# First layer of a two-layer decoder: new orders of the engines' pieces and of the PSUM banks, a straight GpSimd program, added waits

## The edit

In the first layer the order of the pieces of TensorE, ScalarE, VectorE and GpSimd within a half step, their offsets, and the order and numbers of the PSUM banks are others. GpSimd's first layer is written out instead of looped. The two steps of the link chain of `cosine_norms` are split: the second wait stands in `cosines` now. `wait_here` has one element for each kind of statistics. Waits are added in both layers, as the diff shows. Of the orders of ScalarE, VectorE and TensorE the diff gives only the new one, whole; the old ones stand in the kernel above.

```diff
--- before.py
+++ after.py
@@ -171,7 +171,14 @@
     def __call__(self, engine, s, instruction):
         self.n = self.n % self.per_sequence + 1
         instruction.then_inc(self.sem, 1)
-        engine.wait_ge(self.sem, s.times(self.per_sequence, self.n))
+        self.wait(engine, s, self.n)
+
+    def last(self, instruction):
+        self.n = self.n % self.per_sequence + 1
+        instruction.then_inc(self.sem, 1)
+
+    def wait(self, engine, s, n):
+        engine.wait_ge(self.sem, s.times(self.per_sequence, n))
 
 
 def staged(piece):
@@ ...
-        wait_here, pool_waits = sb("wait_here", 1, 1), sb("pool_waits", 1, 2 * UNROLL)
+        wait_here, pool_waits = sb("wait_here", 1, 4), sb("pool_waits", 1, 2 * UNROLL)
...
@@ -419,11 +426,11 @@
 
 
         SETUP = BankUse([0] * BANKS, ["wvT", "wtT", "b1T"], 1)
-        A_ORDER = [(0, "xT", 1), (4, "O1", -1), (2, "vT", -2), (0, "qk0", 1), (4, "S10", 0), (2, "S11", 0),
-                   (3, "D", -2), (7, "Y", -1), (1, "cT", 0), (5, "v0", 0), (1, "tT", 0), (6, "C", -5), (7, "qk2", 1),
-                   (5, "P00", 0), (4, "P01", 0), (6, "qk3", 1), (1, "tnr", -1), (2, "O0", 0), (3, "qk1", 1), (1, "v1", 0),
-                   (3, "tn", 0), (4, "P10", 0), (5, "P11", 0), (2, "x1T", -1), (0, "L", -3), (6, "S00", 1), (1, "S01", 1),
-                   (3, "x2T", -2)]
+        A_ORDER = [(2, "cT", 0), (0, "P01", -1), (7, "P00", -1), (6, "P11", -1), (4, "S00", 0), (1, "S01", 0),
+                   (7, "qk2", 0), (0, "O0", -1), (6, "x1T", -2), (3, "O1", -1), (7, "S10", 0), (6, "S11", 0),
+                   (0, "vT", -2), (2, "C", -5), (5, "v1", 0), (4, "D", -2), (0, "qk0", 1), (3, "x2T", -3),
+                   (2, "Y", -1), (5, "xT", 2), (1, "L", -3), (3, "qk3", 1), (2, "tT", 0), (0, "qk1", 1), (4, "v0", 0),
+                   (1, "tnr", -1), (6, "P10", 0), (3, "tn", 0)]
         AQ = Skewed(SETUP.after, A_ORDER, 2, -5)
 
         F0_ORDER = ["T0", "T1"]
@@ -677,20 +684,20 @@
             x1_norm_of_v, a_keep, a_normalise_probs = staged(x1_norm_of_v), staged(a_keep), staged(a_normalise_probs)
 
             def a_half(h):
-                a_biases(h(0))
-                a_normalise_probs(h(0), 0, 0)
-                x1_norm_of_v(h(-2))
-                a_normalise_probs(h(0), 0, 1)
-                a_rsqrt(h(-1), FRONT)
-                a_normalise_probs(h(0), 1, 0)
-                a_rsqrt(h(-1), MIDDLE)
-                a_normalise_probs(h(0), 1, 1)
-                a_rsqrt(h(-2), BACK)
                 a_keep(h(-2))
-                ctx_norm(h(0))
+                a_normalise_probs(h(1), 1, 0)
+                a_rsqrt(h(0), FRONT)
+                a_normalise_probs(h(1), 0, 1)
+                a_normalise_probs(h(1), 1, 1)
+                a_rsqrt(h(0), MIDDLE)
+                ctx_norm(h(1))
+                a_rsqrt(h(-1), BACK)
                 a_spread_rows(h(-5))
-
-            AQ.run(pool, a_half)
+                a_biases(h(2))
+                a_normalise_probs(h(2), 0, 0)
+                x1_norm_of_v(h(0))
+
+            AQ.run_straight(pool, a_half)
 
             pool.wait_ge(null_n2_ready, 1)
             nc.gpsimd.tensor_tensor(null_rn[:], null_n2[:], minus_half[0:2 * HEADS, 0:1], ALU.pow).then_inc(null_rn_ready, 1)
@@ -720,6 +727,10 @@
 
                 at = NORMS[w]
                 n = "kq".index(w)
+                if w == "q":
+                    pool.wait_ge(r_norm_ready["k"], s.times(1, 1))
+                elif s.start > 0:
+                    pool.wait_ge(r_norm_ready["q"], s.times(1))
                 pool.wait_ge(r_guess_ready, s.times(2, n + 1))
                 nc.gpsimd.tensor_tensor(r_error[:], norm2[:, at], r_norm[:, at], ALU.mult).then_inc(r_error_ready, 1)
                 pool.wait_ge(r_error_ready, s.times(6, 3 * n + 1))
@@ -912,7 +923,8 @@
                 copy(AQ, "v0", s, v[:, s.parity, 0:BANK], lambda b: b[:, :])
 
             def ctx_side(s):
-
+                if s.start >= UNROLL:
+                    read(act, AQ, "D", Seq(s.start - UNROLL, s.reg))
                 b, at = read(act, AQ, "tT", s), slice(s.parity * T, (s.parity + 1) * T)
                 nc.scalar.activation(tT[:, at], b[0:XH, 0:T], ACT.Identity, bias=c_bt[:, 0:1])
                 drained(AQ, "tT", nc.scalar.activation(tT2[:, at], b[0:XH, 0:T], ACT.Square, bias=c_bt[:, 0:1]))
@@ -945,26 +957,26 @@
             route_exp = staged(route_exp)
 
             def a_half(h):
...
+                x1_turned(h(-4))
+                a_o_copy(h(-3))
+                a_exps(h(-2), 0, 0)
+                x1_side(h(-4))
+                a_exps(h(-2), 1, 0)
+                a_exps(h(-2), 0, 1)
+                x2_turned(h(-5))
+                a_qk_copy(h(-1), 0)
+                a_exps(h(-2), 1, 1)
+                ctx_side(h(-2))
+                a_qk_copy(h(-1), 3)
+                a_qk_copy(h(-1), 1)
+                a_v_copy(h(-2))
+                a_p_copy(h(-2), 1)
+                ctx_norm_row(h(-3))
+                a_ctx_turned(h(-1))
+                a_p_copy(h(-2), 0)
+                a_x_turned(h(0))
+                route_exp(h(-5))
+                a_qk_copy(h(-1), 2)
 
             act.wait_ge(c_weights, 16 * 8)
             AQ.run(act, a_half)
@@ -1172,6 +1184,8 @@
                 copy(AQ, "v1", s, v[:, s.parity, BANK:2 * BANK], lambda b: b[:, :])
 
             def ctx_norm2(s):
+                if s.start > 0:
+                    dve.wait_ge(t_norm_ready, s.times(1))
                 copy(AQ, "tn", s, t_norm2[:, 0:1], lambda b: b[:, 0:1])
 
             def ctx_norm_columns(s):
@@ -1207,10 +1221,11 @@
                 taken(dve, AQ, "tnr", s)
                 links_cos(dve, s, nc.vector.tensor_scalar(cosine[:, 0, :], t_norm_row[:, s.parity, :], v_norm[:, 0:1], 1e-8,
                                                           ALU.mult, ALU.max))
-                links_cos(dve, s, nc.vector.reciprocal(cosine[:, 0, :], cosine[:, 0, :]))
+                links_cos.last(nc.vector.reciprocal(cosine[:, 0, :], cosine[:, 0, :]))
 
             def cosines(s):
 
+                links_cos.wait(dve, s, 2)
                 b = read(dve, AQ, "D", s)
                 drained(AQ, "D", nc.vector.tensor_tensor(cosine[:, 0, :], b[:, 0:T], cosine[:, 0, :], ALU.mult))
                 taken(dve, AQ, "D", s)
@@ -1251,6 +1266,8 @@
 
                 if step == 0:
                     taken(dve, AQ, "L", s)
+                    if s.start > 0:
+                        dve.wait_ge(a_chosen, s.times(SOFTMAX + CHOOSING))
                     nc.vector.memset(dve_waits[:], 0.0)
                 else:
                     dve.wait_ge(a_chosen, s.times(SOFTMAX + CHOOSING, step))
@@ -1298,46 +1315,46 @@
             a_choose, a_list_rows = staged(a_choose), staged(a_list_rows)
 
             def a_half(h):
...
+                a_v_copy(h(0))
+                a_inverse(h(0), 1, 0)
+                a_choose(h(-4), 7)
+                cosine_norms(h(-2))
+                a_choose(h(-4), 8)
+                a_project(h(-1))
+                a_inverse(h(0), 0, 1)
+                a_route_logits(h(-3))
+                a_choose(h(-4), 9)
+                cosines(h(-2))
+                a_inverse(h(0), 1, 1)
+                a_choose(h(-4), 10)
+                y_norm(h(-1))
+                ctx_norm2(h(0))
+                a_choose(h(-4), 11)
+                a_p_copy(h(0), 0)
+                a_choose(h(-4), 12)
+                a_list_rows(h(-5), 1)
+                a_p_copy(h(0), 1)
+                a_choose(h(-3), 0)
+                a_list_rows(h(-5), 2)
+                a_choose(h(-3), 1)
+                x1_norm(h(-1))
+                a_choose(h(-3), 2)
+                a_maxima(h(1), 0, 0)
+                a_choose(h(-3), 3)
+                a_maxima(h(1), 0, 1)
+                a_o_copy(h(0))
+                x2_norm(h(-2))
+                a_list_rows(h(-5), 3)
+                a_maxima(h(1), 1, 0)
+                a_list_rows(h(-5), 4)
+                a_inverse(h(1), 0, 0)
+                a_choose(h(-3), 4)
+                a_maxima(h(1), 1, 1)
+                a_choose(h(-3), 5)
+                a_list_rows(h(-4), 0)
+                ctx_norm_columns(h(0))
+                a_choose(h(-3), 6)
+                x1_norm2(h(-1))
 
 
             dve.wait_ge(consts_ready, 1)
@@ -1470,6 +1487,8 @@
                 copy(DQ, "v1", s, v[:, s.parity, BANK:2 * BANK], lambda b: b[:, :])
 
             def x_values(s):
+                if s.start >= UNROLL:
+                    read(dve, DQ, "XO", Seq(s.start - UNROLL, s.reg))
                 b = read(dve, DQ, "vx", s)
                 first = x_vw[:, s.parity, 0, 0, 0:XHD]
                 windows = bass.AP(tensor=first.tensor, offset=first.offset, ap=[list(first.ap[0]), [4 * 32, 4], [32 + XHD, 4], [1, XHD]])
@@ -1491,6 +1510,7 @@
 
             def null_products(s):
 
+                dve.wait_ge(r_norm_ready["q"], s.times(1, 1))
                 b = read(dve, DQ, "N", s)
                 drained(DQ, "N", nc.vector.tensor_tensor(
```

(75 more changed lines are left out.)

## The program it belongs to

```python
# attention: 16 heads of 64
q, k, v = x @ w_q, x @ w_k, x @ w_v              # split into heads
attn = softmax(einsum('bnqd,bnkd->bnqk', q, k) * 64 ** -0.5)
y = einsum('bnqk,bnkd->bnqd', attn, v) @ w_proj + b_proj + x
x = layernorm(x + layernorm(y) * ln_gamma + ln_beta)
# cosine similarities with the context (128 x 128 per sequence)
v, t = x @ Wv.T + bv, ctx @ Wt.T + bt
x = layernorm(x + v @ t.T / maximum(norm(v)[:, None] * norm(t)[None, :], 1e-8))
# experts: top 2 of 8, capacity 256 per expert
probs = softmax(x @ Wg); vals, idx = top_k(probs, 2)
x = layernorm(x + sum_of_chosen(gelu(x @ W1[e] + b1[e]) @ W2[e] + b2[e]))
```

## Where the time went without the edit

| what | us |
|---|---|
| time, median of 3 | 2012.96 |
| profiled execution, its own time | 2012.22 |
| span of its profile | 2010.5 |
| TensorE (PE) busy | 1647.2 (82%) |
| VectorE (DVE) busy | 1500.6 (75%) |
| ScalarE (ACT) busy | 1261.0 (63%) |
| GpSimd (POOL) busy | 1127.8 (56%) |

### Its profile

How to read it: one execution, slowest core, us unless ns; L and a number is a source line. 1 busy time by engine, 2 the same in 40 slices (tenths; PEclk the granted TensorE clock), 3 DMA queues, 4 the chain that set the end, 5 groups by cost and what they waited for, 6 DMA issues and landing times.

```text
span 2010.5 us, 48362 instructions
## 1 busy us (share of the span) xinstructions
PE 1647.2 (82%) x13589; PEld 1260.5 (63%) x13590; DVE 1500.6 (75%) x4709; ACT 1261.0 (63%) x4793; POOL 1127.8 (56%) x2242
## 2 busy tenths in 40 slices
PE   3899999999983768888888888888888888488980
PEld 3777777777773735656666666566666666366660
DVE  1578888888886247888888888888888877566667
ACT  2576776666761347878877788788778787322220
POOL 3356666666664054566665666666656544256661
PEclk9999999999996879899999899999999988599995
DMA  4500000000001140000000000000000000011114
GB/s 136 122 10 14 15 15 15 14 12 14 15 12 34 39 144 8 13 10 16 14 9 14 11 13 14 9 14 14 9 14 13 11 8 4 23 45 48 50 45 126
DMA packets 76617, 58.58 MB, mean 29 GB/s; under 512 B 20928, under 2 KB 68192, under 8 KB 76256
## 3 DMA queue, kind: packets, MB, share of 16 engines
q1 hardware_dynamic: 55280, 33.11, 6.1%
q0 software_dynamic: 8448, 17.35, 3.7%
q10 hardware_dynamic: 12784, 6.94, 1.2%
HBM read 35.83 MB, written 19.44 MB: 27 GB/s over the span
## 4 chain that ended last, share of the span: by engine, by line
PE 21%; DVE 15%; POOL 12%; issue 7%; ACT 6%; DMA 1%; POOLq 0%; DVEq 0%; ACTq 0%; SPq 0%
PE bank L1850 7%; POOL probs L749 5%; PE bank L2071 4%; ACT probs L998 4%; PE bank L2271 3%; PE bank L2259 3%; PE bank L2119 2%; DVE neg_top L1510 2%; DVE pT L1140 2%; POOL d_rstd L703 2%; DVE probs L1502 2%; DVE norm L1457 2%; DVE qkT L1140 2%; POOL a_wq L737 1%; POOL a_wv L737 1%
## 5 line engine op out<-in xcount | busy, mean ns | idle before, releaser
L998 ACT ACTIVATE probs<-probs,neg_top 128x130 f32<-128x130 f32 (+1 forms) x1024 | 397.1, 393 | 31.7 <-DVE neg_top L1523 21.6
L1850 PE MATMUL bank<-ident,probs 128*128 128x128 f32 x1624 | 266.8, 296 | 128.0 <-POOL probs L749 52.6
L1850 PEld LDWEIGHTS bank<-ident,probs 128*128 128x128 f32 x1624 | 199.1, 151 | 192.7 <-issue 78.0
L998 ACT ACTIVATION_READ_ACCUMULATOR probs<-probs,neg_top 128x1 f32 x1024 | 195.5, 191 | 0.0
L1140 DVE COPY pT<-bank 128x512 f32<-128x512 f32 (+2 forms) x272 | 154.9, 570 | 48.0 <-PE bank L1850 47.9
L653 POOL TENSOR_TENSOR probs<-probs,inv_sum 128x512 f32<-128x512 f32 x128 | 132.8, 1038 | 83.4 <-DVE inv_sum L1166 83.4
L891 ACT ACTIVATE probs<-bank,neg_top 128x128 f32<-128x128 f32 x512 | 178.4, 367 | 0.4 <-DVE neg_top L1157 0.4
L2071 PE MATMUL bank<-d_wkv,xT 128*128 128x512 f32 x256 | 167.8, 744 | 1.5 <-ACT xT L878 1.5
L749 POOL TENSOR_TENSOR probs<-probs,inv_sum 128x512 f32<-128x512 f32 x128 | 130.5, 1037 | 42.6 <-DVE inv_sum L1535 42.6
L878 ACT ACTIVATE pT<-bank 128x512 f32<-128x512 f32 x192 | 114.9, 598 | 60.9 <-PE bank L1850 60.9
L1157 DVE TENSOR_REDUCE neg_top<-bank 128x4 f32<-128x512 f32 x128 | 86.3, 677 | 79.8 <-PE bank L1911 79.7
(11 more groups left out here) (352 smaller groups left out, 5073.1 us busy)
## 6 DMA issues: line engine op xcount, KB each, us to landing
f_w<-in_L_ffn_W SPq DMA_DIRECT2D x32, 256.0 KB, 5.2
probs<-lists SPq DMA_DIRECT2D x72, 64.5 KB, 1.8
f_w<-results_of ACTq DMA_DIRECT2D x16, 256.0 KB, 3.9
ctx_in<-in_ctx SPq DMA_DIRECT2D x64, 48.0 KB, 1.8
xin<-in_x SPq DMA_DIRECT2D x32, 64.0 KB, 1.8
rows_in<-t_b SPq DMA_DIRECT2D x1, 2048.0 KB, 12.9
xin<-X SPq DMA_DIRECT2D x32, 64.0 KB, 1.9
t_b<-in_L_ffn_b SPq DMA_DIRECT2D x1, 2048.0 KB, 10.3
```

The costliest lines, as they stand in the source:

```text
L998: done = nc.scalar.activation(probs[:, unit % 2, k, first:], sims[:, unit % 2, k, first:], ACT.Exp, bias=neg_top[:, unit, k:k + 1], accum_ ...
L1850: return nc.tensor.transpose(out, src, ident[0:k, 0:k])
```

## A guess before measuring

The prediction took TensorE to bound the first layer, where the change acts, with only its gaps able to shrink. It summed 2013 - 13 (gaps closed) + 2 (second layer's added waits) = 2002 us, range 1985 to 2016 us.

## On the chip

Change in run time: -1.6%.

The kernel after takes 1980.63 us (median of 4, 1979.92 to 1983.84) against 2013.06 us of the kernel before (median of 4), so 32.4 us less: ratio 0.9841, 95% interval 0.9824 to 0.9858. The profiled execution took 1979.92 us, its span is 1978.1 us.

The account below looks back on a forecast made before the run.

Parts of the forecast that it names:

- added waits in the second layer: Waits in the second layer's VectorE and GpSimd programs: most long satisfied, 2 us allowed as added time.
- longer distances in the new order: First layer, TensorE: more pieces between group 0's turned probabilities and outputs, and between x1's turn and use; 13 us gained.
- The share of 40%: First layer, TensorE's gaps: the new order closes about 40% of 32 us, that is 13 us.
- That gaps are the ceiling: Steady first layer: busy time stays, only TensorE's gaps (5.8 to 6.4 us in 100) can shrink; at most 31 to 34 us.
- up to 9 us more: First layer's 512 products with a_wq, 293 ns against 275 with a_wk: may hide this much waiting inside busy time.
- The straight program brings nothing by itself.: GpSimd's first layer written out: no gain by itself, since GpSimd's longest wait is for VectorE.
- Filling and draining, 0 us: Filling and draining the pipeline follow the chain of one sequence, which stays as long: 0 us.
- The strongest way to slower: Two in-order engines block each other; that and added waits cost 0.2 us per sequence in each layer: 2026 us; slower 0.17.

## Review

### Why the prediction was wrong

The kernel became 32.4 us faster, from 2013.06 to 1980.63 us; 2002 us with a range from 1985 us was forecast. The direction was right, and so was the place of the gain, TensorE's gaps in the first layer. Two terms of the sum were mis-sized: the share of these gaps that would be closed, taken as 40% of 32 us, that is 13 us, where about 80% closed; and the price of the added waits in the second layer, taken as +2 us, where the layer became 6.5 us shorter. What closes the gaps was also read otherwise than the runs show it: as longer distances in the new order, where one bank number and one earlier wait do most of it.

**The main cause** is that TensorE, which bounds the first layer, no longer waits there. It was busy 94.2 and 93.6 us of 100 and is busy 100.00 of 100; a sequence takes 17.02 us instead of 17.84 us. The 31 steps from the first to the last product of the projection of attention's outputs are 22.5 us shorter in all: the first step is 2.7 us longer, since the fourth sequence's x, which is loaded behind the expert weights, now lets TensorE stand for 10.10 us instead of 7.36 us; the last two, where the pipeline drains, are 4.3 us shorter; the 28 between them bring 20.8 us.

**The share of 40%.** TensorE had two gaps in each sequence, of 0.50 and 0.54 us, and the prediction took it that a longer distance shortens them by part. They are separate and have each their own cause. The gap of 0.54 us came from bank 2: the product vT (the cross step's values, transposed) and the attention scores behind it shared it, so the scores waited until ScalarE had read vT. With vT alone moved to bank 3 in the kernel before, 0.54 us became 0 and the time 1998.07 us against 2011.54 us. The gap of 0.50 us came from VectorE, whose copy of the transposed probabilities (pT) was late: with the second wait of the cosine chain alone moved one piece down, the gap shrank by about 0.22 us, a sequence takes 17.62 us and the time is 2002.87 us against 2012.32 us (9.5 us by the medians; in the profiles the experts start 6.9 us sooner). The two, together with the other added waits, in the old orders of all engines, gave 1984.94 us against 2012.32 us, 27.4 of the 32.4 us, at 17.11 us per sequence with a gap of 0.22 to 0.29 us left. So most of the gain does not need the new order of the pieces. The new order closes that last gap, but its products take longer, so it saves only 0.09 us per sequence more. With GpSimd's part looped, as it is in that kernel, the new order measured 1985.90 us: with GpSimd alike in both, it brought nothing that can be told from the old order with the two cures. In the new order both cures are contained: vT (bank 0) and those scores (bank 6) are apart, and the chain is split. Whether the new order would close the gaps without them was not run.

**That gaps are the ceiling** held: the gaps were 1.04 us per sequence and 0.82 us came back. The rest went into products: those with a_wq take 299 ns on average where they took 293 ns, those with a_wv 613 ns where they took 594 ns. The "up to 9 us more" that the prediction saw hidden in the products with a_wq did not appear.

**The added waits in the second layer, +2 us.** The second layer became 6.5 us shorter instead. Most of its sequences take 30.7 us each in both kernels; what went are two stretches where TensorE's granted clock fell to half one time more than in the other sequences. In the kernel before, VectorE paused 0.39 us ahead of the squared norms, twice, 16 sequences apart. TensorE then missed its input for nearly as much longer (idle 0.88 us instead of 0.53 us), its clock fell to 1.2 GHz for some 3 us, and the sequence took 32.40 us instead of 30.73 us, the ones behind it up to 31.46 us. The waits did this not by guarding anything: 40 waits long satisfied, put once ahead of the second layer of the kernel before, gave 2005.82 us against 2012.32 us, and between the first and the last router product of the layer 932.0 us instead of 937.7 us. They lengthen VectorE's written-out program, so the pauses fall on other instructions. In the kernel before the four pauses in the middle of the second layer lie 384, 1024 and 384 records of VectorE apart, all multiples of 128, and 0.67 to 0.69 us behind the end of each begins a packet of 8,192 bytes that fetches instructions. That the pauses go with the fetch places of the program is shown by this; what VectorE does in them is not, as the packet begins only after the pause. The Trainium skill, page "Runtime: NRT & Kernel Launch", section "Instruction fetch mechanics", says that an engine's instructions come in blocks of 256 and that crossing a block is "mostly hidden". Here four of 15 fetch places were not hidden, and a packet holds 8,192 bytes, where the same section gives 16 KiB for a block. GpSimd is ruled out as the cause: it too is late in those two sequences (1.04 and 2.11 us ahead of a gather), but so it is with the 40 waits, where no sequence is longer.

**"The straight program brings nothing by itself."** With GpSimd's part looped again in the kernel after, the time was 1985.90 us, 5.3 us above 1980.63 us, with overlapping intervals. In the trace 1.7 us are in the steady part, every second sequence up to 0.2 us longer; the rest lies in the start of the first layer and in the second layer, where nothing was changed. So the straight program is worth at least these 1.7 us, and the rest is open.

**Filling and draining, 0 us.** The last two steps of the projection, 4.3 us shorter, and the way from there to the experts, 1.7 us shorter, are draining, which was put at nothing. Of the 4.3 us, 1.3 us also appear between two profiles of kernels whose first layers are the same. The first projection starts 1.8 us sooner; the start of the stage differs as much between such profiles, so the 1.8 us are not put down to the change.

**The strongest way to slower**, engines that block each other and waits that cost 0.2 us per sequence and layer, did not show: all the added waits and the split together took 12.6 us off (1998.91 us against 2011.54 us).

### What to carry to other kernels

When the engine that bounds a stage has a few short gaps that come back in each round, follow each one to its cause and price it whole: here a bank shared by two neighbours (0.54 us per sequence) and a wait that stood one piece too early (0.22 us per sequence) made up most of what a complete new order brought. Moving the piece that waits did not help where the engine that feeds it was late as a whole: the outputs one piece later gave 2001.00 us, with vT moved alone it was 1998.07 us. Compare also the stages that a change does not touch, sequence by sequence, since here 0.3% came from the program's length alone.

### What the runs showed of the hardware

VectorE's written-out program has pauses of 0.2 to 0.4 us with no releaser, at fixed places: in the second layer at the same two instructions in four kernels whose second layers are alike (ahead of `neg_top` 0.30 us and of the squared norms 0.38 to 0.39 us, each again 16 sequences later), and at other instructions once waits are added. Counted in VectorE's records, these places are multiples of 128 apart within one record, in the kernel after too (0.30 us at 938.3 and at 1339.4 us, 1281 records), and a packet of 8,192 bytes that fetches instructions begins 0.7 us behind each pause. Most such places show no pause: 4 of 15 in the kernel before. GpSimd shows a like delay, 1.04 and 2.11 us ahead of a gather where it is mostly 0.31 us, at the same two sequences in all nine kernels, GpSimd's first layer written out or looped; with the 40 waits and in the kernel after no sequence is longer for it. A pause of 0.39 us on VectorE costs TensorE 1.67 us in that sequence, with a clock that falls once more after the longer gap (32.40 us against 30.73 us), and more in the next ones.
